# One decoder layer on one core: one static schedule that interleaves QKV, attention and FFN of different batches

## The diff under test

- One list of 48 steps for every engine. Only batch 0's QKV stands ahead of it; the QKV of batches 1 to 3 (`QKV_AT`) and the projection and FFN of batches 0 to 2 stand between the steps. The projection and FFN of batch 3 follow the last step.
- q and k are split into two fp32r parts instead of three bf16 parts: a head needs 3 x 16 = 48 rows for the maxima and 50 for the scores. Two heads of a unit lie in partitions 0 to 63 and 64 to 127 (`SLOT`), and consecutive matmuls alternate between the halves. A ring of four unit buffers (`RING`) is loaded from HBM with 12 transfers for each unit instead of 14.
- The maxima and the scores each use three PSUM banks, in groups of two banks and of one in turn; one reduction or exponential covers a group. One bank (`O_BANK`) takes the weighting of V, and one (`F_BANK`) everything else that stands between the steps, in turn: before a new user's matmuls TensorE waits for the end of the last user's reading (`take_f`). The first FFN matmuls of a batch borrow the three score banks.
- Projection and second FFN matmul use plain fp32 (two and six matmuls for each tile of 128 tokens instead of five and 18), so the hidden activations are no longer split. The value bias goes through the projection into a constant row.

```diff
...
 HPU = 4
 TILE_COLS = 32
-PARTS = 3
-PRODUCTS = 7
-Q_PART = (0, 0, 0, 1, 1, 1, 2)
-K_PART = (0, 1, 2, 0, 1, 2, 0)
-Q_RUNS = ((0, 3, 0, 0), (3, 3, 1, 0), (6, 1, 2, 0))
-K_RUNS = ((0, 3, 0, 1), (3, 3, 0, 1), (6, 1, 0, 0))
-LEAD = 7
+PARTS = 2
+RING = 4
...
+    STEPS = KT * UNITS
+    ELEMS = HPU * KT
+    ALL = ELEMS * UNITS
+    STACK = 3 * HD
+    ROWS = STACK + PARTS
+    SLOT = P // 2
...
+        EARLY = 24
+        IN_WINDOW = 2
...
+        def window_of(n):
+            return (n - 18) // 12 if n >= 18 and (n - 18) % 12 == 0 else None
...
+        def maxima_after(n):
+            if n < 0:
+                return EARLY
+            return min(ALL, EARLY + 6 * (n + 1), 4 * n + 36)
+        QKV_AT = {0: ((1, 0), (1, 1)), 1: ((1, 2), None), 2: ((1, 3), (1, 4)),
+                  5: ((2, 0), (2, 1)), 6: ((2, 2), None), 11: (None, (2, 3)), 12: ((2, 4), None),
+                  9: ((3, 0), (3, 1)), 10: ((3, 2), None), 23: (None, (3, 3)), 24: ((3, 4), None)}
+        MAX_TURN = {1: 1, **{4 * u: u + 1 for u in range(1, UNITS - 1)}}
...
+            def load_unit(u):
+                b, g = divmod(u, GROUPS)
+                for tile in ((0, 1) if g < 2 else (2,)):
+                    sp.wait_ge(stored[b][tile], 16)
+                if u >= RING:
+                    sp.wait_ge(s_full, groups_to(ELEMS * (u - RING + 1)) + 1)
+                for to, side, pieces in ((QS[u % RING], 0, (0, 0, 1)), (KS[u % RING], 1, (0, 1, 0))):
                     tile, half = next((i, j) for i in range(QKT) for j in range(2) if BLOCKS[i][j] == (side, g))
...
+                        for n, part in enumerate(pieces):
+                            at = slot * SLOT + n * HD
+                            sp.dma_start(to[at:at + HD, :, :].rearrange("r h s -> r (h s)").bitcast(F32),
+                                         qk_parts[b, tile, part, rows, :].rearrange("(d h) s -> d h s", d=HD)[
+                                             :, 2 * slot:2 * slot + 2, :].rearrange("d h s -> d (h s)")).then_inc(
+                                                 qk_in[u % RING], 16)
...
+            def split_maximum(u):
+                minus = negmax[:, ELEMS * u:ELEMS * (u + 1)].rearrange("p (t pr sl) -> p t sl pr", t=TT, sl=2)
+                gp.wait_ge(m_free, groups_to(ELEMS * (u + 1)) + (1 if ELEMS * (u + 1) % 3 else 0))
+                if u:
+                    gp.wait_ge(max_turned, u)
+                gp.tensor_copy(mparts[:, :, :, 0, :], minus).then_inc(split_steps, 1)
+                gp.wait_ge(split_steps, 2 * u + 1)
+                gp.tensor_tensor(mparts[:, :, :, 1, :], minus, mparts[:, :, :, 0, :].bitcast(F32), ALU.subtract).then_inc(split_steps, 1)
...
+            def qk_high(b, tile, bank):
+                act.wait_ge(qk_mm, QKT * b + tile + 1)
+                if b:
+                    act.wait_ge(stored[b - 1][tile], 16)
+                act.activation(parts[:, tile, 0, :], ps[:, bank, :], ACT.Identity, bias=qkb[:, tile:tile + 1]).then_inc(hi_done, 1)
...
+            def exps_to(elements):
+                nonlocal exp_groups
+                while emitted(exp_groups) < min(elements, ALL):
+                    these = [e for e in group_elements(exp_groups) if e < ALL]
+                    n, at = these[0] // ELEMS * KT + these[-1] % ELEMS // HPU, these[0] % ELEMS
+                    n = these[-1] // HPU
+                    act.wait_ge(s_full, exp_groups + 1)
+                    if n >= KT:
+                        act.wait_ge(pv_done, n - KT + 1)
+                    if len(these) == 2 and at == ELEMS - 1:
+                        act.activation(prob[:, at, :], ps[:, S_BANK, :], ACT.Exp, scale=SCALE)
+                        act.activation(prob[:, 0, :], ps[:, S_BANK + 1, :], ACT.Exp, scale=SCALE).then_inc(s_free, 1)
+                    else:
+                        bank = S_BANK + these[0] % 3
+                        act.activation(prob[:, at:at + len(these), :], ps[:, bank:bank + len(these), :],
+                                       ACT.Exp, scale=SCALE).then_inc(s_free, 1)
+                    exp_groups += 1
...
+            def qk_low(b, tile, bank):
+                dve.wait_ge(hi_done, QKT * b + tile + 1)
+                dve.scalar_tensor_tensor(parts[:, tile, 1, :], ps[:, bank, :], qkb[:, tile:tile + 1],
+                                         parts[:, tile, 0, :].bitcast(F32), ALU.add, ALU.subtract).then_inc(lo_done, 1)
...
+            def maxima_to(elements):
+                nonlocal max_groups
+                while emitted(max_groups) < min(elements, ALL):
+                    these = [e for e in group_elements(max_groups) if e < ALL]
+                    bank = M_BANK + these[0] % 3
+                    dve.wait_ge(m_full, max_groups + 1)
+                    dve.tensor_reduce(negmax[:, these[0]:these[0] + len(these)], ps[:, bank:bank + len(these), :], AX.X, ALU.max,
+                                      negate=True).then_inc(m_free, 1)
+                    max_groups += 1
...
+            def take_f(semaphore, value):
+                nonlocal f_wait
+                if f_wait:
+                    pe.wait_ge(*f_wait)
+                f_wait = (semaphore, value)
...
+            def qkv_between(b, i):
+                if i < QKT:
+                    take_f(lo_done, QKT * b + i + 1)
+                    qk_tile(b, i, F_BANK)
+                else:
+                    take_f(v_ready, 2 * b + i - QKT + 1)
+                    v_tiles(b, i - QKT, F_BANK)
...
+            def maxima_to(elements):
+                nonlocal max_groups
+                while emitted(max_groups) < min(elements, ALL):
+                    for e in group_elements(max_groups):
+                        if e == ALL:
+                            break
+                        u, t, j = e // ELEMS, e % ELEMS // HPU, e % HPU
+                        if e % ELEMS == 0:
+                            pe.wait_ge(qk_in[u % RING], LOADS * (u // RING + 1))
+                        if e == group_elements(max_groups)[0] and max_groups >= 2:
+                            pe.wait_ge(m_free, max_groups - 1)
+                        if e == 2:
+                            pe.wait_ge(crow_ready, 1)
+                        rows = slice(j % 2 * SLOT, j % 2 * SLOT + STACK)
+                        last = mm(ps[:, M_BANK + e % 3, :], QS[u % RING][rows, j // 2, t * P:(t + 1) * P],
+                                  KS[u % RING][rows, j // 2, :], start=True, stop=True)
+                    last.then_inc(m_full, 1)
+                    max_groups += 1
+            def scores_to(elements):
+                nonlocal score_groups
+                while emitted(score_groups) < min(elements, ALL):
+                    for e in group_elements(score_groups):
+                        if e == ALL:
+                            break
+                        u, kt, j = e // ELEMS, e % ELEMS // HPU, e % HPU
+                        if e % ELEMS == 0:
+                            pe.wait_ge(m_in[u % 2], 32 * (u // 2 + 1))
+                        if e == 0:
+                            pe.wait_ge(ones_in, 16 * 2 * RING)
+                            pe.wait_ge(lo_done, QKT)
+                        if e == group_elements(score_groups)[0]:
+                            if score_groups >= 2:
+                                pe.wait_ge(s_free, score_groups - 1)
+                            if windows:
+                                pe.wait_ge(gelu_done, FT * windows)
+                        rows = slice(j % 2 * SLOT, j % 2 * SLOT + ROWS)
+                        last = mm(ps[:, S_BANK + e % 3, :], KS[u % RING][rows, j // 2, kt * P:(kt + 1) * P],
+                                  QS[u % RING][rows, j // 2, :], start=True, stop=True)
+                    last.then_inc(s_full, 1)
+                    score_groups += 1
...
+                        pe.wait_ge(o_taken, u)
+                for j in range(HPU):
+                    head = j % 2 * 2 + j // 2
+                    last = mm(ps[head * TILE_COLS:(head + 1) * TILE_COLS, O_BANK, :], VU[b % 2][:, kt, g * HPU + head, :],
...
+            def project(b, i, bank):
+                pe.wait_ge(aT_ready, 2 * b + 2)
+                for t in (2 * i, 2 * i + 1):
+                    to = ps[:, bank, (t % 2) * 256:(t % 2) * 256 + C]
+                    mm(to, aT[:, 0, t * P:(t + 1) * P], projT[:, 0, :], start=True, stop=False)
+                    last = mm(to, aT[0:CB, 1, t * P:(t + 1) * P], projT[0:CB, 1, :], start=False, stop=True)
...
+            def ffn2(b, t, bank):
+                pe.wait_ge(gelu_done, FT * (b + 1))
                 for m in range(FT):
-                    if m >= 2:
-                        pe.wait_ge(gelu_done, FT * b + m - 1)
-                    for i, (w, c, n) in enumerate(WX):
-                        last = mm(ps[:, 4 + m % 2, :], w1T[w][:, c, m * P:(m + 1) * P], X[1][n][:, :],
-                                  start=i == 0, stop=i == 4)
-                    last.then_inc(f1_mm, 1)
```

(234 more changed lines are left out.)

904 lines of the change are left out of this document (340 added, 564 removed).

## The program it belongs to

```python
h = weight[x]                                   # gather of 4 x 512 rows of 192
x = layernorm(h)
cs = round_ln_pow2(max|x| ** 0.35 / max|qkv_weight| ** 0.65)   # over all tokens
qkv = (x / cs) @ (qkv_weight * cs).T + qkv_bias
attn = softmax((q @ k.T) * 16 ** -0.5)          # per batch and head, 512 x 512
h = h + (attn @ v) @ proj_weight.T + proj_bias
g = gelu(layernorm(h) @ in_weight.T + in_bias)  # exact gelu, 768 wide
out = h + g @ out_weight
```

## The kernel as it stood

| | |
|---|---|
| median of 3 runs | 317.31 us (316.55 to 317.73) |
| the profiled execution | 317.3 us, its span 315.4 us |
| TensorE matmuls (PE) | 265.1 us, 84% |
| TensorE weight loads (PEld) | 154.5 us, 49% |
| VectorE (DVE) | 238.2 us, 75% |
| ScalarE (ACT) | 178.2 us, 56% |
| GpSimd (POOL) | 83.4 us, 26% |
| chain that ended last | PE 62%, DVE 17%, issue 5%, POOL 5% |

### Its profile

One profiled execution on the slowest core, in us unless ns is written; L12 is line 12 of the kernel. 1 busy time (PEld: TensorE's weight loads), 2 busy tenths in 40 slices (PEclk: granted clock), 3 DMA queues, 4 the chain that ended last, 5 costly groups with the idle time before them and its releaser, 6 DMA issues.

```text
span 315.4 us, 4629 instructions
## 1 busy us (share of the span) xinstructions
PE 265.1 (84%) x1614; PEld 154.5 (49%) x1614; DVE 238.2 (75%) x475; ACT 178.2 (56%) x253; POOL 83.4 (26%) x129
## 2 busy tenths in 40 slices
PE   0323449848789999999999999999998999999995
PEld 0313238725442333333333333233446898998985
DVE  2469878988867889988998998996656966748251
ACT  2432758924356776786776877867573805324240
POOL 5775515541469111011011011031031411010000
PEclk9999959968789999999999999999999999999999
DMA  4850002387634443321322000000000001010101
GB/s 102 191 150 17 0 2 98 116 266 236 211 104 143 141 120 109 117 70 50 117 64 61 3 2 2 2 2 2 2 2 0 1 2 51 2 50 2 50 2 50
DMA packets 16357, 21.38 MB, mean 68 GB/s; under 512 B 5238, under 2 KB 12878, under 8 KB 16334
## 3 DMA queue, kind: packets, MB, share of 16 engines
q1 hardware_dynamic: 15386, 19.37, 20.3%
q0 software_dynamic: 768, 1.57, 2.1%
q10 hardware_dynamic: 180, 0.15, 0.1%
HBM read 14.56 MB, written 6.29 MB: 66 GB/s over the span
## 4 chain that ended last, share of the span: by engine, by line
PE 62%; DVE 17%; issue 5%; POOL 5%; ACT 4%; DMA 4%; SPq 2%; DVEq 0%; POOLq 0%; ACTq 0%
PE ps L945 13%; PE ps L977 12%; PE ps L966 11%; PE ps L1064 9%; PE ps L1052 7%; PE ps L1041 3%; DVE z L662 3%; DVE prob L768 2%; DVE negmax L744 2%; POOL h L435 2%; PE ps L1134 2%; DMA prob<-in_L_ffn_in_weight_dram 2%; DVE parts L770 2%; PE ps L1145 2%; PE ps L992 2%
## 5 line engine op out<-in xcount | busy, mean ns | idle before, releaser
L744 DVE TENSOR_REDUCE negmax<-ps 128x1 f32<-128x512 f32 x192 | 123.5, 686 | 18.6 <-PE ps L945 18.1
L585 ACT ACTIVATE prob<-ps 128x1024 f32<-128x1024 f32 x96 | 93.1, 1022 | 37.2 <-PE ps L966 37.2
L977 PE MATMUL ps<-prob,VU 128*32 128x512 f32 x384 | 51.1, 604 | 0.0
L945 PE MATMUL ps<-KS,QS 112*128 112x512 bf16 x96 | 32.3, 407 | 9.5 <-DVE negmax L744 8.3
L625 ACT ACTIVATE parts<-ps,b 128x512 f32<-128x512 f32 x24 | 16.4, 683 | 37.9 <-DVE h L857 30.0
L945 PE MATMUL ps<-hid_lo,hid_hi 112*128 112x512 bf16 x96 | 28.9, 382 | 0.0
L404 POOL CAST mparts<-negmax 128x16 bf16<-128x16 f32 x12 | 2.6, 220 | 97.3 <-DVE negmax L744 81.4
L1064 PE MATMUL ps<-w_hi,hid_hi 128*128 128x192 f32 x96 | 26.6, 278 | 0.5 <-DVE hid_lo L851 0.4
L1064 PE MATMUL ps<-w_lo,hid_hi 128*128 128x192 f32 x96 | 26.3, 274 | 0.0
L1064 PE MATMUL ps<-w_hi,hid_lo 128*128 128x192 f32 x96 | 26.3, 274 | 0.0
L966 PE MATMUL ps<-hid_hi,hid_lo 115*128 115x512 bf16 x96 | 24.9, 379 | 0.1
(11 more groups left out here) (144 smaller groups left out, 493.8 us busy)
## 6 DMA issues: line engine op xcount, KB each, us to landing
qk_parts<-parts SPq DMA_DIRECT2D x12, 384.0 KB, 3.4
QS<-qk_parts SPq DMA_DIRECT2D x42, 64.0 KB, 2.3
KS<-qk_parts SPq DMA_DIRECT2D x42, 64.0 KB, 2.2
hid_hi<-qk_parts SPq DMA_DIRECT2D x42, 64.0 KB, 2.2
hid_lo<-qk_parts SPq DMA_DIRECT2D x42, 64.0 KB, 2.2
out_dram<-h SPq DMA_DIRECT2D x4, 384.0 KB, 2.4
prob<-in_L_ffn_in_weight_dram SPq DMA_DIRECT2D x1, 576.0 KB
w<-in_L_ffn_out_weight_dram SPq DMA_DIRECT2D x1, 576.0 KB, 5.8
```

Of the source, the lines that this page charges most:

```text
L585: act.activation(prob[:, kt, 2 * pair:2 * pair + 2, :], ps[:, 2 + 2 * pair:4 + 2 * pair, :], ACT.Exp).then_inc(p_ready, 1)
L744: dve.tensor_reduce(negmax[:, bass.ds(unit, 1), t, head].rearrange("p o -> p o"), ps[:, max_bank(TT * head + t, early), :], AX.X, ALU.max, ...
L945: mm(ps[:, max_bank(j, early), :], QS[b % 2][g][0:STACK, head, t * P:(t + 1) * P], KS[b % 2][g][0:STACK, head, :], start=True, stop=True). ...
L977: last = mm(ps[head * TILE_COLS:(head + 1) * TILE_COLS, 6, :], VU[g][:, kt, head, :], prob[:, kt, head, :], start=kt == 0, stop=kt == KT - 1)
```

## Timing with the edit

New time over old: 1.586, so slower.

The changed kernel takes 506.2 us in the median of four runs (502.2 to 515.1) against 317.5 us: slower by a factor of 1.586 (95% interval 1.577 to 1.595). The factor leaves out the longest run, which fell in a slower state and is the one that was profiled, so times read from its trace (span 513.3 us) are some 2% long.

A forecast was written before the change was run, and what follows sets the result against it. TensorE was to go on bounding attention and FFN: 82 us to the first scores, 198 for the steps (188 of TensorE work plus 10 of waits) and 32 for the last batch's end make 312 us, range 291 to 337.

The forecast's parts named there:

- Everything between the steps shares one bank, so I add 10 us of waits.: Between the attention steps: waits on the one shared PSUM bank add 10 us to TensorE's 188 us.
- The prediction's rival: Attention steps: no overlap, or bank waits idle TensorE; step 2.85 us, 36 us more, near 345 us; slower has chance 0.38.
- If two heads in row halves mostly overlap, the eight score and maxima matmuls of a step cost about 1.1 us.: Attention steps: overlap cuts these matmuls from 1.94 to 1.1 us, making a step 2.1 us and 48 steps 101.
- TensorE's sum of 188 us: Step stretch: 101 us of steps, 17 of QKV, 60 of FFN plus projection, 10 of transposes.
- 24 x 2.1: Attention steps: each was to take TensorE 2.1 us, 48 of them 101 us.
- two batches of FFN and projection at 20: Between the steps: FFN plus projection were to take about 20 us a batch, 60 us for three batches.
- 20 narrow QKV matmuls at 0.11: QKV between the steps: 36 narrow matmuls were priced at 4.00 us, within 17 us for three batches' QKV.
- half of the 10 us of transposes: Between the steps: transposes of maxima and outputs were to add 10 us to TensorE's work in all.
- The second FFN matmul in fp32: FFN: six plain fp32 matmuls of 192 columns, about 0.37 us each, 2.2 us against 18 x 0.111, no gain for TensorE.
- 82 forecast: Kernel start: with only batch 0's QKV ahead of attention, first scores come near 82 us, 18 earlier than 100.4.
- VectorE's and ScalarE's work stayed below TensorE's: Step stretch: VectorE at about 110 plus 40 us and ScalarE at about 100 plus 50 stay under TensorE's 188.
- the end behind the last step: Kernel end: the last batch's projection, norm and FFN stand bare, about 32 us.

## Review

### Why the prediction was wrong

The prediction was 312 us (291 to 337), faster; the measurement is 506 us. The main cause is that TensorE, which works in order, waits for the readers of one shared PSUM bank, and these readers stand in ScalarE's and VectorE's programs behind exponentials and maxima whose scores TensorE has yet to issue. With only the order of those two engines changed, so that the readers come first, the kernel took 400.1 us, 106 us less, of the 189 us by which the changed kernel is slower than the one before; with a second shared bank and the old order it took 405.6 us.

- **"Everything between the steps shares one bank, so I add 10 us of waits."** This step failed. The risk was named, and its price was wrong by a factor of ten: 65 uses of the bank, many with a round trip of 1 to 2.5 us in which TensorE stands still (TensorE had 78 us of gaps in the steps), and a lower clock with them. What should have been read from the listing: for each wait of TensorE, what stands ahead of the awaited instruction on its own engine, and whether TensorE feeds that before or after the wait. The prediction's rival, in which the halves don't overlap or the waits idle TensorE, ended near 345 us; that was also far too low, since its 36 us were the loss from a missing overlap of the halves.
- **A full clock was taken for granted.** All durations in the sum came from stretches at a granted clock of 1.00, and the kernel after ran its steps at 0.69. Gaps go with a lower clock: with the readers first, idle time in the steps fell from 78 to 28.5 us and the clock rose to 0.90. The score and maxima matmuls of half depth (48 or 50 rows in one half of the partitions) do as well. In a kernel of the attention steps alone TensorE ran for up to 10.8 us without any gap at 0.50; with the same matmuls over all 128 partitions, and nearly the same idle time in the steps (39 us against 41), the clock of the steps went from 0.57 to 0.97 and the kernel from 383.1 to 333.8 us. In the whole changed kernel that edit brought 506.2 us to 476.0. It also keeps two matmuls from running side by side, so whether depth or pairing counts stays open. Filler matmuls of zeros, which raised the clock of the steps to 0.96 and left every wait alone, brought 506.2 us to 466.3. So an estimate from these three runs, each of which also adds TensorE work, is that the clock by itself is worth some 30 to 50 us. It also lengthens the round trips, which hold matmuls: the weighting inside one took 1.87 us where it had taken 1.00.
- **"If two heads in row halves mostly overlap, the eight score and maxima matmuls of a step cost about 1.1 us."** The halves do overlap, but the saving is small. In 24 steps of the kernel with the readers first, at a clock of 1.00, the 192 score and maxima matmuls took 42.8 us from each one's start to the next start on TensorE, idle time left out: 1.78 us a step, against 1.94 before. Of the 0.84 us a step that the change was to save, 0.16 came. There are 72 pairs that start together (within 0.06 us); groups of two and of one, divided by waits, leave 48 without a partner. And each of these 120 starts, pair or not, holds TensorE for 0.33 us in the median, whether full or half depth follows, where full-depth matmuls of as many columns start 0.23 us apart. Against the 1.1 us this is 16 us in these 24 steps.
- **TensorE's sum of 188 us was too small.** For those 24 steps it comes to about 98 us (24 x 2.1, two batches of FFN and projection at 20, 20 narrow QKV matmuls at 0.11, half of the 10 us of transposes); measured were 121.5 us of work and 134 us in all. Besides the 16 us, FFN and projection with their transposes took 45 us instead of 40. The second FFN matmul in fp32 was rightly priced: 12 records, six matmuls, in 2.15 us against 2.2.
- **What held.** The first scores came at 78.7 us against 82 forecast and 100.4 before; VectorE's and ScalarE's work stayed below TensorE's (137 and 142 us in the steps against 245, with the readers first); and the end behind the last step took 38 us with the readers first, against 32.

The miss of 194 us is then 106 us for the order of the readers with the clock that follows from it, and 88 us that are left with the readers first. Nearly all of these lie in the steps: from the first scores to the last weighting they took 282 us against 198, of which 251 us were TensorE's work (188 reckoned) and 30.5 us idle time (10 reckoned). The first scores came 3 us early, and the end took 6 us more. How much of the 63 us of additional work is the clock was not tried by a run; 24 us of it stand in the 24 steps at the full clock.

### What to carry to other kernels

In a static schedule an in-order engine that shares one buffer among many users is only as fast as its slowest reader's place in the reader's own program: put what frees a shared buffer ahead of anything that its producer still has to feed, and count each such wait as a full round trip, not as a fraction. When work is taken out of TensorE's rows (half-depth matmuls), price the result at both clock levels, because a lighter stream may run at the lower one and give back more than it saved. Overlap of stages gained nothing here: even with the readers first the kernel stayed 82 us behind the one before (400.1 against 318.3 us).

### What the runs showed of the hardware

A TensorE with no gap in its work can stay at its lower clock. In a kernel with the attention steps alone, a stretch of 10.8 us that was busy to the last tenth had a granted clock of 0.50 (1.2 of 2.4 GHz) with score and maxima matmuls 48 or 50 rows deep beside the weighting. With the same instructions over 128 rows, and idle time that differed by 2 us in some 200, the clock of the steps was 0.97 instead of 0.57. No run separates the depth from the running side by side of two half-depth matmuls. Full-depth matmuls can run at the lower level without a gap for a while too: in the whole changed kernel ten of the FFN's, among six of the maxima, behind stretches with gaps at 0.50 and right before the clock rose to 1.00 (start:end, us, busy us of five engines with counts, TensorE first, then granted clock, DMA share, GB/s):

```profile
251.60:258.10 6.50, 6.50 (x16) 3.72 (x15) 2.04 (x3) 3.33 (x4) 0.00 (x0) 0.50 0.00 0
```

The Trainium skill, page "TensorE: Matmul & The Clock Gate", section "HAM oscillation — how this bites in real kernels", puts a falling clock down to idle gaps of TensorE, and to longer ones than the 2.5 us that were the longest in these steps. The trace agrees with the direction (clock 0.69 in the steps, 0.90 once the gaps were shorter), but by that rule the clock should not have fallen here at all, in the stretches without a gap least of all. The measurement decides: low clocks came with shorter gaps and with none.

Two matmuls in different halves of the partitions run side by side. In the order of time of the changed kernel (start us, us, line, names, shapes, count), at the full clock:

```profile
269.94 0.50 PE L952 MATMUL ps<-QS,KS 50*128 50x512 f32 x1
270.36 2.22 PE L1025 MATMUL ps<-w,hid 128*128 128x192 f32 x12
272.51 0.50 PE L952 MATMUL ps<-QS,KS 50*128 50x512 f32 x2
```

Two take the same 0.50 us as one. The same page of the Trainium skill, section "Why this matters for your kernels", says that matmuls of small depth run concurrently when their operands lie in different row groups; this trace agrees for halves in fp32r.
